# Second layer of a two-layer graph attention kernel: another order of its projection units, with the second pair of query and key tiles staged in other memory

**Profiler page.** How to read it: one execution, slowest core, us unless ns; L and a number is a source line. 1 busy time by engine, 2 the same in 40 slices (tenths; PEclk the granted TensorE clock), 3 DMA queues, 4 the chain that set the end, 5 groups by cost and what they waited for, 6 DMA issues and landing times.

```text
span 4478.4 us, 133217 instructions
## 1 busy us (share of the span) xinstructions
PE 4336.5 (97%) x48414; PEld 3830.7 (86%) x48414; DVE 3051.2 (68%) x5894; ACT 3135.5 (70%) x5898; POOL 1208.4 (27%) x1275
## 2 busy tenths in 40 slices
PE   8999999999999999999999999999999999999998
PEld 7987889878898788887888878888788887888887
DVE  5647966479664896647966488664886648866487
ACT  5837968379673796738967389673886738877388
POOL 5324310243102431034310343112430124301243
PEclk9999999999999999999999999999999999999999
DMA  6513122131220312303123031230311312113121
GB/s 201 177 70 87 46 71 86 51 87 46 71 103 34 94 39 71 123 22 85 49 62 136 16 80 59 55 131 19 78 61 52 131 25 71 62 52 131 34 68 56
DMA packets 106466, 334.99 MB, mean 75 GB/s; under 512 B 20336, under 2 KB 38896, under 8 KB 102384
## 3 DMA queue, kind: packets, MB, share of 16 engines
q1 hardware_dynamic: 91296, 281.67, 19.6%
q0 software_dynamic: 14544, 44.86, 3.9%
HBM read 233.26 MB, written 30.28 MB: 59 GB/s over the span
## 4 chain that ended last, share of the span: by engine, by line
PE 43%; issue 42%; POOL 7%; DVE 3%; ACT 2%; DMA 2%; SPq 1%; POOLq 0%; DVEq 0%; ACTq 0%
PE ps L1282 15%; PE ps L1326 9%; PE ps L1192 8%; PE ps L1133 3%; PE ps L1135 3%; PE ps L1134 3%; POOL stat L557 2%; DMA arena<-stg 1%; POOL O L837 1%; POOL X L822 1%; POOL X L833 1%; POOL stat L555 1%; PE ps L1212 1%; PE ps L1241 1%; ACT arena L444 1%
## 5 line engine op out<-in xcount | busy, mean ns | idle before, releaser
L969 ACT ACTIVATE T<-T,nmax 128x1024 f32<-128x1024 f32 x1264 | 1458.6, 1158 | 84.9 <-DVE nmax L1083 84.9
L1083 DVE CUSTOM_DVE_ANT_0 T<-ps,A 128x1024 f32<-128x1024 f32 x1184 | 1413.0, 1220 | 137.1 <-PE ps L1212 134.7
L961 ACT COPY PT<-ps 128x512 f32<-128x512 f32 x1280 | 745.6, 583 | 201.7 <-PE ps L1241 123.6
L1326 PE MATMUL ps<-PT,V 128*48 128x128 f32 (+1 forms) x20480 | 875.5, 274 | 0.0
L1326 PEld LDWEIGHTS ps<-PT,V 128*48 128x48 f32 (+1 forms) x20480 | 758.6, 115 | 84.8 <-issue 65.1
L1282 PE MATMUL ps<-ident,T 128*128 128x128 f32 x6016 | 795.1, 275 | 4.7 <-ACT PT L961 4.3
L1282 PEld LDWEIGHTS ps<-ident,T 128*128 128x128 f32 x6016 | 690.1, 141 | 120.7 <-issue 39.0
L555 POOL TENSOR_TENSOR stat<-stat,small 128x1 f32<-128x1 f32 x256 | 69.5, 272 | 2348.4 <-ACT V L977 1733.1
L1097 DVE COPY PT<-ps 128x512 f32<-128x512 f32 x832 | 571.6, 687 | 117.5 <-PE ps L1282 109.4
L1192 PE MATMUL ps<-arena 96*128 96x512 f32 x1536 | 552.7, 441 | 23.3 <-DVE nmax L1083 20.8
L1212 PE MATMUL ps<-arena 48*128 48x512 f32 x3072 | 451.4, 414 | 2.5 <-issue 2.5
(11 more groups left out here) (130 smaller groups left out, 7114.0 us busy)
## 6 DMA issues: line engine op xcount, KB each, us to landing
arena<-split_ff SPq DMA_DIRECT2D x96, 768.0 KB, 15.3
A<-in_adj SPq DMA_DIRECT2D x120, 512.0 KB, 3.6
wqk<-split_qk SPq DMA_DIRECT2D x96, 384.0 KB, 4.8
wv<-split_v SPq DMA_DIRECT2D x16, 1152.0 KB, 6.9
arena<-stg SPq DMA_DIRECT2D x120, 128.0 KB, 5.4
X<-in_x SPq DMA_DIRECT2D x72, 192.0 KB, 3.6
out<-O SPq DMA_DIRECT2D x64, 192.0 KB, 1.9
arena<-stg SPq DMA_DIRECT2D x160, 64.0 KB, 3.0
```

Source lines behind the costliest of these rows:

```text
L961: nc.scalar.copy(*pt_half(l, i, 0)).then_inc(pt_evacA, 1)
L969: nc.scalar.activation(t_slot(l, s), t_slot(l, s), ACT.Exp, bias=nmax[:, t, h:h + 1], scale=-1.0, accum_out=rsum[:, t, h:h + 1]).then_inc( ...
L1083: nc.vector.tensor_tensor_reduce(t_slot(l, s).rearrange("p (a n) -> p a n", a=2), ps[:, 2 * (s % 2):2 * (s % 2) + 2, :], adj_rows(l, t).re ...
L1326: mm = pe.matmul(ps[j * vc:j * vc + HD[l], 7, 0:P], V[:, k, v_cols(l, s2 % HEADS[l])], PT[:, pt_slot(s2), k, :], start=(k == 0), stop=(k = ...
```

**Starting point.**

| what | value |
|---|---|
| profiled execution | 4480.87 us, span 4478.4 us |
| TensorE, VectorE, ScalarE, GpSimd busy | 97%, 68%, 70%, 27% of the span |
| granted TensorE clock, mean | 0.994 |
| second layer's projection of one graph: first qk product to first use of scores by VectorE | 1449.01 to 1496.65 us |
| ScalarE's first high part there | 1451.29 us, taking 0.69 us |
| TensorE waiting for the low part in `stg` (line 600), all graphs | 16.0 us |
| TensorE waiting for the low part in `O` (line 600), all graphs | 9.2 us |
| TensorE waiting for unit weights `wqk`, all graphs | 9.9 us |

**Reference program.**

```
# x (8, 1024, 384), adj (8, 1024, 1024), float32; 8 independent graphs
# layer 0: 8 heads of 48, attention with adj added to the scores, output product, RMS norm,
#          feed-forward 384 -> 1536 -> 384 with silu, RMS norm; residual and layer norm
# layer 1 (the one changed): 12 heads of 32
q, k, v = (split_heads(x @ W + b, 12) for W, b in ((Wq, bq), (Wk, bk), (Wv, bv)))
scores = q @ k.T / sqrt(32) + beta * adj
scores = where(adj > 0, scores, -9e15)
out = softmax(scores) @ v
x = layernorm(x + out)
```

**Modification.** The second layer gets its own order of units: the first halves of four query and key units come first, before the transposes of the second half of x; then the second halves of the same four, then units 4 and 5. The second pair (units 2 and 3) is no longer staged in `stg` but in the `arena` blocks of the stacks of heads 10 and 11, so only unit 4 waits for copies out of `stg`, and those of the first pair. The stack copies of the third pair wait until the second pair has been copied out, and so do the third pair's own copies. The second pair's copies are cut in two halves like the first pair's. Copies of first halves are all issued by SyncE. The engines' own copies of each pair come behind later units (`SHIFTS`). The four first unit weights are loaded ahead of wv, and SyncE no longer waits for all of x before its first copies. Weights of units 4 and 5 are still asked for behind the second-half copies of units 0 and 1 in SyncE's order.

```diff
+FIRST_UNITS = [("x", k, 0) for k in range(KT)] + [("qk", u, 0) for u in range(2)]
+UNITS = (FIRST_UNITS + [... as before ...],
+         FIRST_UNITS + [("qk", 2, 0), ("qk", 3, 0), ("v", 0, 0)] + [("x", k, 1) for k in range(KT)] + [("v", 1, 0)]
+         + [("qk", u, 1) for u in range(4)] + [("v", 2, 0), ("qk", 4, 0), ("qk", 4, 1)]
+         + [("v", 3, 0), ("qk", 5, 0), ("qk", 5, 1)]
          + [("v", t, 1) for t in range(TPC, QT)])
...
+SHIFTS = {("qk", 3, 1): 0, ("qk", 4, 1): 1, ("qk", 5, 1): 2}
 COPIES = ([(u, 1, (0, 1)) for u in range(QK)],
-          [(u, c, (part,)) for c in range(NC) for part in range(2) for u in range(2)]
-          + [(u, 1, (part,)) for u in range(2, QK) for part in range(2)])
+          [(u, 0, (part,)) for part in range(2) for u in range(4)]
+          + [(u, 1, (part,)) for u in range(QK) for part in range(2)])
...
-    return layer == 1 and m == 0
+    return layer == 1 and m <= 1
...
+    a, b = HELPED
+    return [move + (int((i + 1) * a // b > i * a // b and not (halved(layer, m) and move[-1] == 0)),)
+            for i, move in enumerate(moves)]
...
+    if (layer, m) == (1, 1):
+        return 3 + is_k
...
+            if l == 1 and m == KT - 1 and parts == (0,):
+                for queue in range(2):
+                    wait_alone(eng, stacked[queue][3 + is_k], b * staged(1, KT - 1, 3 + is_k, queue) + staged(1, 1, 3 + is_k, queue))
+                wait_alone(eng, shifted[is_k], b * KT + 2)
...
+            if u // 2 == 1:
+                c = stack_col(u % 2, HEADS[1] - 2 + part)
+                return arena[:, c:c + N]
...
-                        first_weights(sp, l, range(4))
-                        sp.wait_ge(x_ready, b * QT + QT)
-                        sp.dma_start(adj_rows(l, 0), adj[b, 0:P, :]).then_inc(adj_in[0], 16)
+                        for u in range(4):
+                            unit_weights(sp, l, u)
+                        sp.dma_start(f32(wv[:]).rearrange("p h k n -> p (h k n)"), d_v[l]).then_inc(wv_in, 16)
                     for u, c, parts in COPIES[l]:
                         copy_stacks(sp, b, l, u, c, parts, 0)
+                        if l == 1 and (u, c, parts) == (3, 0, (0,)):
+                            sp.wait_ge(x_ready, b * QT + QT)
+                            sp.dma_start(adj_rows(l, 0), adj[b, 0:P, :]).then_inc(adj_in[0], 16)
...
-                    if l == 1 and c == 0 and 0 < i // 2 and i != QK - 1:
-                        wait_stacks(act, b, l, m - 1, is_k)
-                        act.wait_ge(shifted[is_k], b * KT + m)
+                    if l == 1 and c == 0 and i == QK - 2:
+                        wait_stacks(act, b, l, 0, is_k)
+                        act.wait_ge(shifted[is_k], b * KT + 1)
...
-                    if l == 1 and c == 1 and not is_k:
-                        act.wait_ge(proj_hi, b * 2 * SPLIT + l * SPLIT + splits_through(n))
-                        shift_unit(nc.scalar.copy, i)
+                    if l == 1 and UNITS[1][n] in SHIFTS:
+                        sm = SHIFTS[UNITS[1][n]]
+                        act.wait_ge(proj_hi, b * 2 * SPLIT + l * SPLIT + splits_through(l, done(1, "qk", 2 * sm, 1) - 1))
+                        if sm == KT - 1:
+                            wait_stacks(act, b, l, 1, 0)
+                            act.wait_ge(shifted[0], b * KT + 2)
+                        shift_unit(nc.scalar.copy, 2 * sm)
```

More of the change, by code:

```diff
@@ L45 @@
 QK = 2 * KT
-UNITS = ([("x", k, 0) for k in range(KT)] + [("qk", u, 0) for u in range(2)] + [("v", t, 0) for t in range(2)]
+FIRST_UNITS = [("x", k, 0) for k in range(KT)] + [("qk", u, 0) for u in range(2)]
+UNITS = (FIRST_UNITS + [("v", t, 0) for t in range(2)]
          + [("x", k, 1) for k in range(KT)] + [("v", 2, 0)] + [("qk", u, 1) for u in range(2)]
          + [("qk", 2, 0), ("qk", 2, 1), ("v", TPC - 1, 0)] + [("qk", u, c) for u in range(3, QK) for c in range(NC)]
+         + [("v", t, 1) for t in range(TPC, QT)],
+         FIRST_UNITS + [("qk", 2, 0), ("qk", 3, 0), ("v", 0, 0)] + [("x", k, 1) for k in range(KT)] + [("v", 1, 0)]
+         + [("qk", u, 1) for u in range(4)] + [("v", 2, 0), ("qk", 4, 0), ("qk", 4, 1)]
+         + [("v", 3, 0), ("qk", 5, 0), ("qk", 5, 1)]
          + [("v", t, 1) for t in range(TPC, QT)])
-PROJ = len(UNITS)
+PROJ = len(UNITS[0])
 SPLIT = PROJ - QT
@@ L71, with done, splits_through @@
 NORM_LAST = (7, 8, 9)
[L74 to L81, removed]
+def done(l, kind, i, c):
+    return UNITS[l].index((kind, i, c)) + 1
+def splits_through(l, n):
+    return sum(kind != "v" for kind, _, _ in UNITS[l % 2][0:n + 1])
 def bank_of(l, n):
@@ L144, in stack_dmas @@
                     moves.append((j * HD[1], HD[1], part, stack_col(is_k, m * (P // HD[1]) + j), row, c))
-    return [move + (int((i + 1) * HELPED[0] // HELPED[1] > i * HELPED[0] // HELPED[1]),) for i, move in enumerate(moves)]
+    a, b = HELPED
+    return [move + (int((i + 1) * a // b > i * a // b and not (halved(layer, m) and move[-1] == 0)),)
+            for i, move in enumerate(moves)]
 def stack_sem(layer, m, is_k):
+    if (layer, m) == (1, 1):
+        return 3 + is_k
     return 2 if (layer, m, is_k) == (1, KT - 1, 1) else is_k
@@ L257, in gnn_kernel @@
         proj_done = sem("proj_done")
-        stacked = [[sem(f"stacked_{w}_{e}") for w in ("q", "k", "last")] for e in ("sync", "gpsimd")]
+        stacked = [[sem(f"stacked_{w}_{e}") for w in ("q", "k", "last", "mid_q", "mid_k")] for e in ("sync", "gpsimd")]
         shifted = [sem("shifted_q"), sem("shifted_k")]
@@ L426, in copy_stacks @@
             cols = slice(chunk * CH, (chunk + 1) * CH) if halved(l, m) else slice(0, N)
-            n = done("qk", u, chunk)
+            n = done(l, "qk", u, chunk)
+            if l == 1 and m == KT - 1 and parts == (0,):
+                for queue in range(2):
+                    wait_alone(eng, stacked[queue][3 + is_k], b * staged(1, KT - 1, 3 + is_k, queue) + staged(1, 1, 3 + is_k, queue))
+                wait_alone(eng, shifted[is_k], b * KT + 2)
             if parts == (0,):
-                wait_alone(eng, proj_hi, b * 2 * SPLIT + l * SPLIT + splits_through(n - 1))
+                wait_alone(eng, proj_hi, b * 2 * SPLIT + l * SPLIT + splits_through(l, n - 1))
             else:
@@ L447, in wait_stacks @@
         def wait_stacks(eng, b, l, m, is_k):
-            for s in (is_k,) if stack_sem(l, m, is_k) == is_k else (is_k, 2):
+            s_ = stack_sem(l, m, is_k)
+            for s in (is_k, 2) if s_ == 2 else (s_,):
                 for queue in range(2):
@@ L583, in lo_unit @@
         def lo_unit(dve, b, l, n):
-            kind, i, c = UNITS[n]
+            kind, i, c = UNITS[l % 2][n]
             src, sl = ps[:, bank_of(l, n), :], slice(c * CH, (c + 1) * CH)
@@ L590, in lo_unit @@
                 return
-            splits = sum(kind_ != "v" for kind_, _, _ in UNITS[0:n + 1])
+            splits = splits_through(l, n)
             dve.wait_ge(proj_hi, b * 2 * SPLIT + l * SPLIT + splits)
@@ L703, in _ @@
                                 wait_alone(sp, split_out, EARLY_OUT)
-                            sp.wait_ge(proj_ready, b * 2 * PROJ + l * PROJ + done("qk", u, 1))
+                            sp.wait_ge(proj_ready, b * 2 * PROJ + l * PROJ + done(l, "qk", u, 1))
                             unit_weights(sp, l, u + 4)
-                        if u == 3 and 1 in parts:
+                        if u == 3 and c == NC - 1 and 1 in parts:
                             sp.dma_start(adj_rows(l, l), adj[b, l * P:(l + 1) * P, :]).then_inc(adj_in[l], 16)
@@ L853, in mask @@
                     if t == 1:
-                        pool.wait_ge(proj_ready, b * 2 * PROJ + PROJ + done("qk", QK - 1, 1))
+                        pool.wait_ge(proj_ready, b * 2 * PROJ + PROJ + done(1, "qk", QK - 1, 1))
                     pool.wait_ge(mask_ready, b * QT + t)
@@ L1041, in _ @@
                         lo_unit(dve, b, l, n)
[L1042 to L1045, removed]
+                        if l == 1 and UNITS[1][n] in SHIFTS:
+                            sm = SHIFTS[UNITS[1][n]]
+                            dve.wait_ge(proj_hi, b * 2 * SPLIT + l * SPLIT + splits_through(l, done(1, "qk", 2 * sm + 1, 1) - 1))
+                            if sm == KT - 1:
+                                wait_stacks(dve, b, 1, 1, 1)
+                                dve.wait_ge(shifted[1], b * KT + 2)
+                            shift_unit(dve.tensor_copy, 2 * sm + 1)
                         if l == 1 and n == PROJ - QT:
@@ L1078, in _ @@
                             if l == 1 and s == 0:
-                                wait_stacks(dve, b, 1, 1, 1)
+                                wait_stacks(dve, b, 1, 0, 1)
                             wait_alone(dve, scores_ready, b * NSTEP + STEP0[l] + s + 1)
@@ L1163, in project @@
                     if i == 0:
-                        pe.wait_ge(proj_done, b * 2 * PROJ + l * PROJ + done("x", KT - 1, c))
```

(3 more changed lines are left out.)

**Outcome.** The edit hardly moved the run time (+0.27%).

The changed kernel takes 4487.99 us (median of 9 runs, 4486.81 to 4489.46) against 4476.59 us before (9 runs, 4474.64 to 4479.59). The ratio is 1.0027 with a 95% interval of 1.0018 to 1.0036: slower by 11.4 us, where 26 us less were forecast.

The account below looks back on a forecast made before the run. The prediction took the second layer's projection, up to VectorE's first scores, as what counts. Between 2.5 us gained with late weights and 5.5 in time it took 3.3, eight times, 26 us: likeliest 4450 us, range 4428 to 4474.

Parts of the forecast that it names:

- The first step: Second layer's projection: ScalarE's 16 waits for copies out of the staging, 75.3 us over all graphs, would both go per graph.
- The new wait: TensorE before unit 4 in each graph: waits about 6 us for weights, in place of the old 1.36.
- The failed term: SyncE's queue ahead of unit 4's weights: 37 copies at 0.51 to 0.59 us each, from about 1452 to 1473.
- The landing: Unit 4's weights, from issue to use: 4.3 us, so there near 1478 us.
- The moment of the first copy: SyncE's stack copies in the second layer's projection: issued from about 1452 us, copies starting some 5 us earlier.
- slow case: An issue costs 0.82 us: weights near 1488, first scores near 1503, 7 us later per graph, 4532 us; chance of slower 0.13.
- the forecast gain: Second layer's projection, per graph: first scores near 1494 instead of 1496.65 us, 2.5 us gained.
- The case with weights in time: Second layer's projection: the wait for the second pair's copies ends it near 1491 us, 5.5 us gained per graph.
- The strongest rivals: From the follow-up runs: DMA bandwidth (above 4456 us with whole copies) or late own copies (4464 or less); no chances given.

**Why the prediction was wrong.**

The main cause: in the changed kernel SyncE issues 37 stack copies ahead of the weights of the second layer's fifth query/key unit (unit 4), so TensorE stands still for 9 us in each of the 8 graphs (71.8 us in all, 9.9 before) and resumes at half clock. With these weights and unit 5's asked for earlier in the same queue, and nothing else changed, the kernel takes 4449.8 us, 0.9934 of before, instead of 4488.0 us, 1.0027 of before.

**The first step, that ScalarE's wait for the staging copies would go, was right.** It was 75.3 us before and there is none after.

**The new wait was foreseen, but its size was wrong.** The prediction said that the weights would queue behind 37 copies and TensorE would wait some 6 us. It waited 9.0. The failed term was the price of an issue: the prediction took 0.51 to 0.59 us, the duration of the instruction, as the step from one to the next, 21 us for all. The queue's real step is 0.63 us in the first eight and 0.67 on average over 38 issues, a load of adj among them that the prediction left out: 25.4 us, 4.4 more. The landing took 3.6 us and not 4.3, and the forecast had been rounded up by 0.7, so the weights arrive 3.1 us later, counted from the start of the stretch, than forecast. The moment of the first copy was forecast rightly, 0.7 us into the stretch against 0.8. The rows of the kernel before gave only bounds: the median duration of 0.59 us is a lower bound on the step, and 0.82 us, with waits in it, an upper one. The prediction's slow case, 0.82 us for an issue, named the right mechanism. Its sum had slips (37 issues at 0.82 and the landing give 1487 us and not 1488, and scores at 1503 are 6.4 us later and not 7), and a step of 0.67 was enough for a small loss, together with what follows.

**Behind the wait, the half clock was missing.** TensorE's clock was at 1.00 before the idle, at 0.50 (1.2 of 2.4 GHz) late in it, and the ten first matmuls behind it start 0.43 us apart instead of 0.23, 2.0 us a graph. The prediction put this at nothing. The Trainium skill, "TensorE: Matmul & The Clock Gate", section "Wait — 56ns, not 53.3ns?", gives 426.7 ns from start to start for 512 columns on a cold array, and this trace agrees, with 0.43 us.

**The sum then comes out.** From the weights' landing to the first scores the prediction had 16 us (1478 to 1494); it was 18.8 (1483.9 to 1502.7), 2.0 of it the clock. With the 3.1 us of late weights that is 5.8 us a graph, which turns the forecast gain (2.65 us to 1494, called 2.5) into 3.2 us lost, as that graph's traces give it: 48.55 us from first high part to first scores, 45.36 before. On average of the 8 graphs it is 2.8 us (48.5 and 45.7): 22 us.

**Some 12 us of that come back elsewhere, which nobody had forecast.** Before, the granted clock was 0.83 in the first 20 us of the second layer's attention in six of eight graphs, and it is 1.00 there in all after the change. From the first scores to the next graph, graphs with 0.83 take some 1.3 us longer than those with 1.00 in the kernel before. Over the seven intervals between graphs 9.3 us less are spent after the change, some 6.5 of them in the five with 0.83 before. The last graph's attention takes 1.7 us less, and the first stretch starts 0.7 us earlier. That leaves 10.5 us between the last VectorE instructions of the two traces (4468.3 and 4478.8 us), where the medians differ by 11.4. Why the clock falls there before and not after was not tried. TensorE's waits alone don't tell the two apart: before, it waits up to 1.9 us there both in the third graph, which kept 1.00, and in the fourth, at 0.83.

**Other placements of the engines' own copies would have saved as much as was lost, but they are not what made the change slower than before.** With them behind the second and fourth units, and TensorE still waiting 73.8 us for weights, the kernel takes 4476.6 us, 0.9993 of before: 11 us less, 15 by the ratios. But ScalarE's 4.2 us of own copies between units 4 and 5 and VectorE's 3.52 us in the end were there before the change too.

**The case with weights in time was also too good.** The prediction gave it 5.5 us a graph, held by the second pair's copies alone. With the weights asked for earlier the stretch is 2.9 us shorter than before (42.8 us). ScalarE waits 39.2 us in the eight graphs for the first pair's copies there, which the prediction put at nothing, and VectorE 13.8 us for the second pair's. That this kernel takes 4449.8 us, the likeliest time of the prediction, is chance.

**The strongest rivals fell.** If transfer bandwidth had been the limit, fewer and larger copies of the same bytes would have changed little: with the second pair's copies whole, 21 copies instead of 37 ahead of the weights, the kernel takes 4403.0 us, 0.9828 of before, and the weights' wait is 5.8 us in the eight graphs, 1.9 at most in one. If late own copies had been the main cause, moving them forward would have brought the 38 us that the weights' new place brings; it brought 11. GpSimd issuing 12 of the first-half copies gives 4454.9 us, 0.9942 of before, with a wait of 4.4 us left and again at half clock. The Trainium skill, "DMA: Bandwidth & Descriptors", section "Issuing engines are not separate DMA queues", says that spreading DMAs over engines saves only the sequencer's time to initiate them, "which is usually small relative to the DMA itself". Here that saving was not small: a copy of 64 KB takes 2.1 us to land and 0.63 us to issue, 62 copies stand in one queue in each graph, and giving 12 of them to GpSimd took 33 us off the kernel.

The range of 4428 to 4474 us was too narrow as well: it let the price of an issue vary by nothing but the 0.82 us case, when 0.1 us on each of 37 issues is 3.7 us in each of 8 graphs, 30 us.

**What to carry to other kernels.**

When a change cuts transfers into more pieces, count what each queue issues ahead of every load that something waits for, and price an issue by the distance between starts in a dense run of the trace, not by its duration. A load whose buffer is long free belongs ahead of transfers that can wait; moving two of them was worth 38 us here, and undoing the cut 85. And price an idle TensorE with what follows it: behind the waits of 4 to 10 us looked at here, 6 to 13 matmuls ran at half clock, 1.2 to 2.7 us more.

**What the hardware showed that was not expected.**

- SyncE's dense issues of 64 KB copies step by 0.63 us and more though the median duration shown is 0.59 us; 38 took 25.4 us. A copy that lands in 2.1 us is thus cheap on the DMA engines (their share was 0.59 to 0.73 in the stretch) and dear in the queue.
- An idle of 9.0 us and one of 4.4 us both ended with the granted clock at 0.50, with 0.43 us between matmul starts against 0.23. The half clock lasted beyond the idle: to some 1488.4 us in the one case, after work had resumed at 1483.9.
- The clock was 0.83 over the first 20 us of an attention stage whose neighbours, the same work in other graphs, had 1.00, and those graphs took some 1.3 us more. It was so in six graphs before, in none after, and in seven with the weights asked for earlier; what decides it, no run shows.
- VectorE's last four copies of 32 rows took 2.78 us, 0.68 each. They took 3.52 to 3.58 us, the last copy alone 1.43, wherever that copy started after GpSimd's first operation on the mask. The two are seen together in every graph of the six traces; no run varied the one alone.
